# Values in pieces of 512 columns on odd beats, and another order of scores and maxima on TensorE

## The diff under test

Second layer only (`causal` is false). The values of one key tile are multiplied in one piece of 512 query columns, on the odd beats 5, 7, 9 and 11 after a group's start, where there were eight pieces of 256, two of them on beat 6 and one on each of the beats 7 to 12. `values` still cuts a piece at the end of the diagonal block, since the columns behind it take the decayed values `VD`. On even beats PE issues both scores before the maxima; on odd beats one score, the maxima, and the other score. ACT copies out `Ob` at the start of beat 12, ahead of that beat's exponentials. One early projection moves from beat 3 to beat 2.

```diff
@@ -557,20 +557,19 @@
 
         CHUNKS = ({5: ((0, 0, 256),), 6: ((0, 256, 512),), 7: ((1, 128, 512),), 8: ((3, 384, 512), (2, 256, 512))}
                   if causal else
-                  {6: ((0, 0, 256), (0, 256, 512)), 7: ((1, 0, 256),), 8: ((1, 256, 512),), 9: ((2, 0, 256),),
-                   10: ((2, 256, 512),), 11: ((3, 0, 256),), 12: ((3, 256, 512),)})
+                  {5: ((0, 0, 512),), 7: ((1, 0, 512),), 9: ((2, 0, 512),), 11: ((3, 0, 512),)})
         NCH = sum(len(c) for c in CHUNKS.values())
-        OEV_AT = max(CHUNKS)
+        OEV_AT = max(CHUNKS) + (0 if causal else 1)
         END = BEATS + OEV_AT - BPG + 1
 
         NEXT_FILLS = {(6, 16): "eln", (6, 20): "elog", (7, 10): "erw"} if causal else {(6, 20): "sln"}
 
-        EARLY = {0: "ln", 2: "q", 5: "k"} if causal else {0: "ln", 3: "q", 6: "k"}
+        EARLY = {0: "ln", 2: "q", 5: "k"} if causal else {0: "ln", 2: "q", 6: "k"}
         FIRST = 2
 
         UNITS = 3 if causal else 4
         UNIT_OF = {0: 0, 1: 1, 3: 1, 2: 2} if causal else {0: 0, 1: 1, 2: 2, 3: 3}
-        CH_DONE = (2, 4, 5) if causal else (2, 4, 6, 8)
+        CH_DONE = (2, 4, 5) if causal else (1, 2, 3, 4)
 
         def slots_S(beat):
 
@@ -798,11 +797,15 @@
                 finish_project(pe, sb, s, b, out[:, 0, :]).then_inc(s["m_fill"], 1)
 
             for beat in range(START, END):
+                scores = slots_S(beat)
+                cut = (1 if beat % 2 else 2) if not causal else 0
+                for _, G, t, c in scores[:cut]:
+                    key_score(G, t, c)
                 if m_of(beat) is not None:
                     max_score(*m_of(beat))
                 if causal and out_of(beat) is not None:
                     out_proj(out_of(beat))
-                for _, G, t, c in slots_S(beat):
+                for _, G, t, c in scores[cut:]:
                     key_score(G, t, c)
                 tops = [name for name in fills(beat) if name[0] == "max"]
                 if causal:
@@ -900,15 +903,18 @@
                 nc.scalar.activation(Oev[:, g, :], Ob[:, 0, :], ACT.Copy).then_inc(s["oev"], 1)
 
             for beat in range(START, END):
+                done, off = divmod(beat - OEV_AT, BPG)
+                if not causal and off == 0 and 0 <= done < ALLG:
+                    read_O(done)
                 for _, G, t, c in slots_S(beat):
                     exp(G, t, c)
                 tops = [name for name in fills(beat) if name[0] == "max"]
                 if causal:
                     for name in tops:
                         shift_rows(name[1])
-                G, off = divmod(beat - OEV_AT, BPG)
-                if off == 0 and 0 <= G < ALLG:
-                    read_O(G)
+                done, off = divmod(beat - OEV_AT, BPG)
+                if causal and off == 0 and 0 <= done < ALLG:
+                    read_O(done)
                 if causal and beat % BPB == 12 and 1 <= beat // BPB <= 3:
                     w, src = ((sb["w_raw"]["w1"], "w1"), (sb["w_raw"]["w3"], "w3"), (sb["w2"], "w2"))[beat // BPB - 1]
                     a.dma_start(w[:], dram[src]).then_inc(sb["experts_loaded"], 16)
```

## The computation

```python
qkv = x @ W_qkv + b_qkv
q, k, v = jnp.split(qkv, 3, axis=-1)        # each to (B, H, T, D)
...
alibi = jnp.minimum(idx[None, :] - idx[:, None], 0).astype(jnp.float32)
bias = slopes[:, None, None] * alibi
scores = jnp.einsum('bhtd,bhsd->bhts', q, k) * scale + bias[None]
w = jax.nn.softmax(scores, axis=-1)
y = jnp.einsum('bhts,bhsd->bhtd', w, v)
y = y.transpose(0, 2, 1, 3).reshape(B, T, C)
return y @ W_proj + b_proj
```

## Baseline

| | |
|---|---|
| median of 3 runs | 1029.92 us (1029.21 to 1030.1) |
| the profiled execution | 1028.94 us, span 1027.2 us |
| PE, DVE, ACT, POOL busy over the span | 91%, 76%, 73%, 53% |
| PE, DVE, ACT, POOL busy from 640 to 920 us | 266.77, 243.21, 242.90, 210.18 us of 280 |
| TensorE clock granted from 640 to 920 us | 1.00 |
| one projection of q or k on PE (L404, two matmuls) | 1.13 us |
| transposes of one input (L392) | 0.66 us |
| output projection (L343) | 0.94 us |
| projection of v (L401) | 1.16 us |

### One profiled run, no edit

The page is one execution under the profiler, slowest core; times in us unless marked ns, Lnnn a source line. Parts: engine busy times, 40 slices in busy tenths (PEclk is TensorE's granted clock), DMA queues, the critical chain, the costliest instruction groups (busy, mean ns, idle before and its releaser), DMA issues. The chain is left out here.

```text
span 1027.2 us, 23002 instructions
## 1 busy us (share of the span) xinstructions
PE 931.0 (91%) x8664; PEld 513.0 (50%) x8664; DVE 776.5 (76%) x1319; ACT 747.8 (73%) x1380; POOL 541.3 (53%) x755
## 2 busy tenths in 40 slices
PE   4789989889888999999999799999999999989896
PEld 3234343343436888888888533333333333333575
DVE  4778878878864776767777678979788898994476
ACT  2388878878786566666665488888888888889663
POOL 4376766677632121322111078687777869666343
PEclk8599999999999999999999999999999999999999
DMA  7323332221104522425233021211202021100011
GB/s 181 96 74 121 114 104 78 74 76 50 51 26 124 167 82 74 114 90 148 61 106 96 20 84 30 59 35 53 75 14 77 13 84 35 56 13 14 25 32 52
DMA packets 63598, 73.91 MB, mean 72 GB/s; under 512 B 14136, under 2 KB 46008, under 8 KB 63104
## 3 DMA queue, kind: packets, MB, share of 16 engines
q1 hardware_dynamic: 62336, 69.23, 23.5%
q10 hardware_dynamic: 1152, 3.21, 1.0%
HBM read 39.24 MB, written 2.77 MB: 41 GB/s over the span
## 5 line engine op out<-in xcount | busy, mean ns | idle before, releaser
L872 ACT ACTIVATE at_E<-at_Sb 128x512 f32<-128x512 f32 x832 | 440.9, 597 | 75.7 <-PE at_Sb L718 70.2
L944 DVE TENSOR_REDUCE mx<-at_Mb 128x2 f32<-128x1024 f32 x242 | 280.6, 1216 | 40.3 <-PE at_Mb L681 39.1
L718 PE MATMUL at_Sb<-QP,KP 64*128 64x512 bf16 (+3 forms) x1024 | 202.3, 342 | 16.7 <-ACT full_k L419 7.1
L766 PE MATMUL at_Ob<-at_E,VP 128*32 128x256 f32 (+2 forms) x2816 | 204.5, 371 | 2.2 <-POOL at_E L1046 1.0
L1046 POOL TENSOR_TENSOR at_E<-at_E,factor 128x512 f32<-128x512 f32 x128 | 162.3, 1273 | 65.3 <-ACT at_E L872 55.7
L681 PE MATMUL at_Mb<-KP,QP 62*128 62x512 bf16 x996 | 169.7, 348 | 8.5 <-DVE mx L944 6.5
L947 DVE TENSOR_REDUCE mx<-at_Mb 128x2 f32<-128x768 f32 (+1 forms) x128 | 136.7, 1085 | 52.9 <-PE at_Mb L681 51.8
L1057 POOL TENSOR_SCALAR_AFFINE_SELECT at_E<-at_E 128x512 f32<-128x512 f32 x128 | 80.0, 645 | 71.8 <-ACT at_E L872 71.8
L718 PEld LDWEIGHTS at_Sb<-QP,KP 64*128 64x128 bf16 x1024 | 73.5, 95 | 82.6 <-ACT at_E L872 37.9
L766 PEld LDWEIGHTS at_Ob<-at_E,VP 128*32 128x32 f32 x2816 | 58.2, 108 | 88.1 <-issue 65.6
L1498 DVE TENSOR_TENSOR ex_hh<-ex_R,ex_th 128x512 f32<-128x512 f32 x88 | 64.6, 734 | 49.4 <-ACT ex_th L1435 48.7
(11 more groups left out here) (213 smaller groups left out, 1441.8 us busy)
## 6 DMA issues: line engine op xcount, KB each, us to landing
QP<-q SPq DMA_DIRECT2D x96, 128.0 KB, 2.4
KP<-k SPq DMA_DIRECT2D x91, 128.0 KB, 2.4
ex_R<-rw_dram SPq DMA_DIRECT2D x32, 256.0 KB, 3.5
ctxN<-Oev SPq DMA_DIRECT2D x16, 256.0 KB, 2.5
denB<-rdram SPq DMA_DIRECT2D x64, 64.0 KB
ex_R<-rw_dram SPq DMA_DIRECT2D x16, 224.0 KB, 3.5
ex_R<-rw_dram SPq DMA_DIRECT2D x16, 192.0 KB, 3.3
ex_R<-rw_dram SPq DMA_DIRECT2D x16, 160.0 KB, 2.8
```

Source lines behind the costliest of these rows:

```text
L718: return pe.matmul(out[:, at:at + SEQ - q0], KP[p0:p0 + ROWS_H, b % 2, 2 * g + a, kt * P:(kt + 1) * P], QP[p0:p0 + ROWS_H, b % 2, 2 * g + ...
L766: last = pe.matmul(Ob[VW * i:VW * (i + 1), 0, q0:q1], weights_of(b, G, kt, i, q0), moving, start=(kt == 0 and q0 == 0), stop=False, skip_g ...
L872: nc.scalar.activation(dst, src, ACT.Exp).then_inc(s["s_read"], 1)
L944: v.tensor_reduce(mx[:, G % 2, :, t % 2, t // 2], src, AX.X, ALU.max).then_inc(s["m_read"], 1)
```

## Forecast, written ahead of the run

DVE was taken to set the plain beats, with most of PE's extra 15 us hidden; 0.8 us of DVE's idle time per batch, 6 us over eight batches, was to go, giving 1024 us, range 1012 to 1036.

## Measured

New time over old: 1.0094, so slower.

The change makes the kernel slower: 1039.58 us (median of 4 runs, 1036.97 to 1041.41) against 1029.72 us (median of 4), a ratio of 1.0094 with a 95% interval of 1.0076 to 1.0113. I had predicted 1024 us, with 1036 us as the upper end.

A forecast was written before the change was run, and what follows sets the result against it.

The forecast's parts named there:

- Values in four long pieces save PE 0.39 us a group: PE in the second layer's attention: four bursts of 512 columns take 4.04 us a group instead of 4.43, 0.39 less.
- Scores and maxima that no longer run side by side cost PE 0.85 us a group: PE on odd beats: maxima between two scores, each streaming alone, about 0.21 us more every second beat, 0.85 a group.
- PE has slack in plain beats, so its extra work is hidden: Undisturbed second-layer beats: PE takes 1.11 us against DVE's 1.16, hiding most of PE's extra 0.46 us a group.
- refilled one by one as ACT frees them: Second layer's attention: the three score banks get new scores singly as ACT frees them, counted as a gain without own size.
- With the values off the even beats DVE gets back 0.8 us of its idle time in each batch: Even beats with projections: longest gap between maxima or scores shrinks about half a microsecond; DVE idles 0.8 us less per batch.
- The 0.8 us a group that DVE was said to idle: Second layer, where PE also carries transposes and projections: DVE idles 28.0 us of 280, about 0.8 for each of 32 groups.
- Little from the end of the layer: End of the second layer: little of the gain was expected there, no size given.
- The strongest way to the other side: Where PE limits (all four fills): lone streams paid fully, bursts starve ACT, half of 15 us shows: 1037 us; slower 0.28.

## Afterwards

### Why the prediction was wrong

The change made the kernel 0.94% slower, 1039.58 us, where I had predicted 1024. The main cause is the burst of 1.0 us, the values of 512 columns in one piece, that now stands on PE behind a score which has to wait for a bank. Two beats have four scores and only three banks, so one score waits until ACT has finished the first exponential after the last burst. Burst (1.0 us), first exponential (starts 0.42 us after its score and frees the bank 0.65 us later) and waiting score (0.32 us) form a loop of 2.40 us for two beats. Before, two beats took PE 2.22 us and DVE about 2.3. The long pieces alone, with the old order of scores and maxima, made the kernel 0.84% slower (0.58 to 1.09%). At the end of the layer, where there are no maxima, two beats went from 1.97 to 2.40 us, and back to 1.96 with the bursts halved. With half of the values left out in both kernels, so that a burst takes 0.57 us, they are 5.7 us apart instead of 9.9.

It is not the only cause, and the parts don't add up. ACT copies `Ob` out once per group, and the distances between these copies tell where the 11.4 us of the profiled executions were lost. The new order alone, with short pieces, costs 0.84% as well, and either of the two is enough to lose about 4 us or more in the first 24 groups. Together they lose 4.2 us there, less than the long pieces alone (8.9 us). That fits the loop, in which the scores now come out first after the burst, 0.22 us earlier (2.40 us for two beats instead of 2.63). The next four groups lost 4.8 us, of which 2.7 are an accident: DVE and POOL collide there twice. The last three lost 2.5.

Point by point:

- *Values in four long pieces save PE 0.39 us a group.* The price of a piece of 512 columns was right: it takes 1.0 us in the new kernel too. But PE's time was not what limited the kernel. With half of the layer's values left out, the kernel before became only 0.3% faster (at a mean granted clock of 0.971 instead of 0.981, so this is a lower bound of what PE's time is worth).
- *Scores and maxima that no longer run side by side cost PE 0.85 us a group.* Wrong, and by all of it. Score, maxima, score take 0.54 us up to the values, as pair and pair did. With this order on odd beats alone the kernel took 1031.84 us, 0.25% more than before. By the copies 1.9 us of that lie in the four groups with DVE's collision, which happened once there, and 2.0 us in the first 24 groups, where DVE waited 2.0 us longer for a transfer (3.2 against 1.2).
- *PE has slack in plain beats, so its extra work is hidden.* The comparison was of sums: PE's work in two beats, 2.3 us, against DVE's 2.32. (Even that was tight: DVE's eight reductions had one late start among them, and without it two take 2.26.) The chain through ACT and the banks was not in it, and it is longer than either. This is the step that failed most: I wrote that the score banks would be "refilled one by one as ACT frees them", took that for a gain, and did not follow it round once. All its terms stood in the trace before the change: an exponential starts about 0.4 us after its score and takes 0.6, a burst of 512 columns takes 1.01.
- *With the values off the even beats DVE gets back 0.8 us of its idle time in each batch.* It got back nothing: from the first to the 25th copy it stood idle 39.1 us before and 39.0 after, and on top of that its reductions now start later without a gap that shows as idle time. (The 0.8 us a group that DVE was said to idle was too small as well. The 28.0 us were waited in 280 us, which are 24.5 groups and not 32, so it was 1.1.) The four groups of a batch took 46.62 us instead of 45.80. In 16 groups (copies 8 to 24) the records show 128 reductions; before, 87 of the 127 gaps from one start to the next were at most 1.175 us, that is, the next tile was already there, and after the change 48. The group with both projections of q and k, where the gain was to be, took 13.12 us instead of 13.02.
- *Little from the end of the layer.* The last seven groups lost 7.2 of the 11.4 us: 2.5 in the last three, where the loop runs and 0.6 of it goes when ACT's copy is put back behind the exponentials, and 4.8 in the four before them, 2.7 of which went when DVE's two normalisations were placed one beat earlier (the kernel then took 1034.38 us).
- *The strongest way to the other side* was that long bursts would starve ACT as well, at 1037 us. Half of its mechanism was right, and its time within 3 us; I gave all slower outcomes together only 0.28.

What the new order on even beats costs was in none of the points. Both scores now stand in front of the maxima; when they wait for ACT, which is reading a projection or copying `Ob`, the maxima wait with them, although DVE has room. With the new order and short pieces DVE idled 0.68 us at once where before the maxima had been sent on. With the old order put back on even beats that kernel fell from 1037.47 to 1031.84 us, and four groups from 46.7 to between 45.8 and 46.5; 1.6 us of this is from the stretch with the collisions, of which it has one instead of two. How the loss of the first 24 groups is shared between the loop and this effect in the full change is not settled, since taking away either one leaves 4 us or more, and the changed kernel with the old order on even beats alone was not run.

### What to carry to other kernels

An engine that works in program order and shares a ring of n buffers with another closes a loop whenever it fills more than n of them per round: add up the long item, the other engine's latency to the first freed buffer and the way back, and compare that, not the busy sums, with the slowest engine. Making bursts longer at the same total lengthens that loop, and moving the waiting item does not cure it, since another takes its place (with the last score of odd beats moved behind the burst the kernel took 1062.92 us). In such an order, what feeds the engine that sets the pace belongs in front of what may have to wait.

### What the runs showed of the hardware that was not expected

- A DVE instruction of 0.34 us took 1.36 us (1358 ns) when a POOL multiplication of 1.27 us began 0.01 us after it; it ended 0.08 us after POOL's. In the kernel before, POOL started 0.05 us (47 ns) after the last of the same four, and then POOL's took 1.41 us and DVE's was left alone. In the kernel with the new order and short pieces POOL started 41 and 25 ns after DVE, and DVE lost again (1403 and 1378 ns). So in these traces the side changes somewhere between 41 and 47 ns of distance. The Trainium skill, "SBUF — State Buffer", section "Who interferes with whom", says that the two share one pair of ports, that whoever starts first has it for the whole instruction, and that DVE's `tensor_scalar` can be of the kind that takes it. The trace agrees on the full block where DVE loses. On who wins it is not so plain: by the recorded starts DVE was first in all of these cases, and lost in all but one.
- After the first of these collisions in the changed kernel PE had stood idle for 1.89 us, and the granted clock then fell to 0.68 on average from 897 to 900 us and to 0.85 from 900 to 905 us. From 899 to 901 us it was 0.50, the lower of its two levels (1.2 GHz of 2.4). It is 1.00 in the rest of the stretch up to the 29th copy, also after the second collision, where PE had stood idle for 1.89 us as well. One burst of values took 1.4 us instead of 1.0 (897.52 to 898.90). The view of the windows (us, busy of each engine, clock granted, DMA share, GB/s):

```profile
897.00:900.00 3.00, 3.00 (x16) 0.48 (x16) 2.21 (x3) 1.59 (x3) 2.85 (x5) 0.68 0.00 0
900.00:905.00 5.00, 4.96 (x40) 2.51 (x40) 3.90 (x4) 3.67 (x9) 1.51 (x2) 0.85 0.01 2
```

- Four streams of 512 columns on alternate row halves take PE 0.54 us up to the next kind of work, in the order maxima, maxima, score, score and in the order score, maxima, maxima, score alike. In the kernel with the second order on odd beats alone, 55 of 72 odd beats of the first 24 groups had 0.54 us and 54 of the 72 even ones; before it was 120 of 144.
